# Layers 2 and 3 of a graph network: the first query half attends in two key halves, its first four steps inside the join

## The diff under test

The first query half gets two guards: one over the first four key tiles (part 0) and one over all eight (part 1); the second half keeps one (part 2). Steps 0 to 3 use part 0 and are placed in the join, together with their AV. Before step 4's AV, ScalarE multiplies the sums in PSUM by exp(C1 - C0). Nine steps of a layer have mask and guard added by TensorE in place of four, and VectorE adds no mask. Head bias, layer 3's first scores, values and scans are placed earlier; most WARM items go. The scans of part 0 have a floor of -6.0e4. In layer 1 VectorE splits the probabilities of step 30 in place of step 31.

```diff
-DVE_LOW1 = (3, 7, 10, 13, 17, 21, 25, 28, 31)
+DVE_LOW1 = (3, 7, 10, 13, 17, 21, 25, 28, 30)
-PE_MASK = tuple((layer, s) for layer in (2, 3) for s in (0, 1, T, T + 1))
-DVE_MASK = ((2, 7), (3, 7), (3, 10), (3, 13), (3, 15))
+PE_MASK = tuple((layer, s) for layer in (2, 3) for s in (0, 1, 2, 3, 4, 5, 8, 9, 15))
+PE_WHOLE = (2, 3, 15)
+FIRST = HT
...
-             (10, ("V", 2, 0), ("SC", 2, 0)), (11, ("LN2", 0)), (15, ("SV", 2, 0)), (16, ("SB", 2, 0)))
+             (10, ("V", 2, 0), ("SC", 2, 0)), (11, ("LN2", 0)), (14, ("SV", 2, 0)), (16, ("SB", 2, 0), ("SA", 2, 0), ("V2", 0)),
+             (17, ("WO", 1), ("G", 2, 0, 0, 0), ("G", 2, 0, 1, 0), ("G", 2, 0, 2, 0)))
...
-    put(("WO", 1), ("WARM", 2, 6), ("G", 2, 0, 0, 0), ("G", 2, 0, 1, 0), ("OT", 1), ("WARM", 3, 6))
-    put(("G", 2, 0, 2, 0), ("G", 2, 0, 3, 0), ("WP", 1), ("N2", 0))
...
         if layer == 2:
-            put(("LN", 2, 1), ("RT", 2, 1), ("WARM", 12), ("NR", 2, 1), ("T", 2, 1), ("SA", 2, 0), *g[1][0][0:2], ("V", 2, 1))
-            put(("LN2", 1), ("SC", 2, 1), ("V2", 0), ("WARM", 9), ("SV", 2, 1), ("SB", 2, 1), ("XM", 0), ("XM", 1))
-            put(("WARM", 8), ("N2", 1), *g[0][1], ("V2", 1), *guard[0])
+            put(g[0][0][3], ("C", 2, 0), ("OT", 1), *open_first)
+            step(2, 0)
+            step(2, 1)
+            put(("WP", 1), ("LN", 2, 1), ("RT", 2, 1), ("MC", 2, 2), ("MC", 2, 3), ("AV", 2, 0), ("NR", 2, 1), ("T", 2, 1))
+            step(2, 2)
+            step(2, 3)
+            put(*g[1][0][0:2], ("V", 2, 1), ("LN2", 1), ("SC", 2, 1), ("AV", 2, 1), ("AV", 2, 2), g[1][0][2], ("N2", 1))
+            put(("SV", 2, 1), ("SB", 2, 1), ("AV", 2, 3), ("XM", 0), ("XM", 1), ("V2", 1), *g[0][1])
         else:
-            put(("SC", 3, 0), ("SV", 3, 0), ("SB", 3, 0), ("ELU", 1), ("LN", 3, 1), ("RT", 3, 1), ("V", 3, 0), ("SA", 3, 0))
-            put(("WARM", 6), ("NR", 3, 1), ("T", 3, 1), ("WARM", 2), *g[0][0], ("SC", 3, 1), ("SV", 3, 1), g[1][0][0])
-            put(("SB", 3, 1), *g[0][1], ("V", 3, 1), *guard[0], *g[1][0][1:3])
+            put(*open_first, ("WARM", 8, spare), ("ELU", 1), ("LN", 3, 1), ("RT", 3, 1), ("NR", 3, 1), ("T", 3, 1), ("MC", 3, 2))
+            for s in range(3):
+                step(3, s)
+            put(("SC", 3, 1), ("SV", 3, 1), ("MC", 3, 3))
+            step(3, 3)
+            put(("SB", 3, 1), ("AV", 3, 0), ("AV", 3, 1), ("V", 3, 1), *g[0][1])
+        put(("MB", layer, 4), ("MB", layer, 5), ("WARM", 4, spare), ("C", layer, 1), ("CB", layer, 1))
...
+            beside[15] += [("SC", 3, 0), ("SV", 3, 0)]
+            beside[16] += [("SB", 3, 0), ("V", 3, 0)]
+            beside[17] += [("SA", 3, 0), *g3, ("C", 3, 0)]
...
+            def add_c(bk, part, opens=False):
+                for n in range(HT):
+                    last = pe.matmul(bk[:, tile_cols(n)], c_col[:, part, n:n + 1].to_broadcast([P, P]), ident_h[:],
+                                     start=(opens and n == 0), stop=(n == HT - 1), skip_group_check=True)
+                return last
+            def whole_masked(layer, s):
+                bk = open_masked(layer, s)
+                pe.wait_ge(c_ready, nth("C", layer, part_of(s)))
+                add_c(bk, part_of(s)).then_inc(wk_full, 1)
...
+            def fade_first(layer):
+                act.wait_ge(sink_s, layer - 1)
+                act.activation(fade_gat[:], sink[:], ACT.Exp).then_inc(fade_gat_s, 1)
+                act.wait_ge(fade_gat_s, layer - 1)
+                act.wait_ge(av_done, nth("AV", layer, FIRST - 1))
+                for n in range(HT):
+                    bk, col = acc_place(0, n)
+                    sums = bank[:, bk, col:col + VW]
+                    last = act.activation(sums, sums, ACT.Copy, scale=fade_gat[:, n:n + 1])
+                last.then_inc(first_faded, 1)
...
+                if part == 1:
+                    dve.wait_ge(c_ready, nth("C", layer, 1))
+                    dve.tensor_tensor(sink[:], c_col[:, 1], c_col[:, 0], ALU.subtract).then_inc(sink_s, 1)
...
-                dve.tensor_tensor(zm[:, s % 4], z[:, s % 4], mask_t[:, kt, cols_of(hf)], ALU.add).then_inc(zm_dve, 1)
```

More of the change, by code:

```diff
@@ L55 @@
 DVE_LOW0 = (0, 2, 3, 5, 6)
-DVE_LOW1 = (3, 7, 10, 13, 17, 21, 25, 28, 31)
+DVE_LOW1 = (3, 7, 10, 13, 17, 21, 25, 28, 30)
 EXTRA_S1 = (3, 5, 7, 9, 11, 13)
-PE_MASK = tuple((layer, s) for layer in (2, 3) for s in (0, 1, T, T + 1))
-DVE_MASK = ((2, 7), (3, 7), (3, 10), (3, 13), (3, 15))
+PE_MASK = tuple((layer, s) for layer in (2, 3) for s in (0, 1, 2, 3, 4, 5, 8, 9, 15))
+PE_WHOLE = (2, 3, 15)
+FIRST = HT
+S_FLOOR = -6.0e4
 S1_ROW0, S1_ROW1 = DK, 3 * DH
@@ L77, in block_of, with c_bank, part_of @@
     return j // 2 if u < HEADS else 1
+def c_bank(layer, part):
+    return S2_BANK + (part - 1 if layer == 2 else 2 - part)
+def part_of(s):
+    return 0 if s < FIRST else 1 + s // T
 def make_schedule():
@@ L167, in make_schedule @@
         put(*mid[s])
+        if s == steps - 1:
+            put(("N2", 0))
         if 1 <= s <= steps:
@@ L177, in make_schedule, with step @@
         put(*tail[s])
-    put(("WO", 1), ("WARM", 2, 6), ("G", 2, 0, 0, 0), ("G", 2, 0, 1, 0), ("OT", 1), ("WARM", 3, 6))
-    put(("G", 2, 0, 2, 0), ("G", 2, 0, 3, 0), ("WP", 1), ("N2", 0))
+    def step(layer, s):
+        put(("Z", layer, s), ("ZM", layer, s), ("EXP", layer, s))
     for layer in (2, 3):
         g = [[[("G", layer, hf, t, kh) for t in range(HT)] for kh in range(2)] for hf in range(2)]
-        guard = [[("C", layer, hf)] + [("MB", *at) for at in PE_MASK if at[0] == layer and at[1] // T == hf] +
-                 [("CB", layer, hf)] for hf in range(2)]
+        spare = c_bank(layer, 1)
+        open_first = [("MB", layer, 0), ("MB", layer, 1), ("CA", layer)]
@@ L194, in make_schedule @@
-        steps = 2 * T
[L195 to L200, removed]
-        if layer == 2:
[L202 to L205, removed]
@@ L206, in make_schedule @@
-        for s in range(steps + LAG):
+            put(g[0][0][3], ("C", 2, 0), ("OT", 1), *open_first)
[6 more added lines that the diff above has]
+            put(("SV", 2, 1), ("SB", 2, 1), ("AV", 2, 3), ("XM", 0), ("XM", 1), ("V2", 1), *g[0][1])
+        else:
+            put(*open_first, ("WARM", 8, spare), ("ELU", 1), ("LN", 3, 1), ("RT", 3, 1), ("NR", 3, 1), ("T", 3, 1), ("MC", 3, 2))
[4 more added lines that the diff above has]
+            put(("SB", 3, 1), ("AV", 3, 0), ("AV", 3, 1), ("V", 3, 1), *g[0][1])
@@ new lines, in make_schedule @@
+        put(("MB", layer, 4), ("MB", layer, 5), ("WARM", 4, spare), ("C", layer, 1), ("CB", layer, 1))
+        if layer == 3:
+            put(("AV", 3, 2), ("AV", 3, 3))
+        steps = 2 * T
+        beside = {s: [] for s in range(FIRST, steps + LAG)}
+        left = g[1][0][3:] if layer == 2 else g[1][0]
+        beside[4] += [("SA", layer, 1), *left[:2], g[1][1][0]]
+        beside[5] += [("FD", layer), *left[2:], *g[1][1][1:3]]
+        beside[6] += [g[1][1][3], ("C", layer, 2)]
+        beside[7] += [("MB", layer, T), ("MB", layer, T + 1), ("CB", layer, 2)]
@@ new lines, in make_schedule @@
+        beside[13] += [("MC", layer, steps - 1)]
+        if layer == 2:
+            g3 = [("G", 3, 0, t, 0) for t in range(HT)]
+            beside[11] += [("ELU", 0)]
+            beside[12] += [("LN", 3, 0), ("RT", 3, 0)]
+            beside[13] += [("NR", 3, 0)]
+            beside[14] += [("T", 3, 0)]
+            beside[15] += [("SC", 3, 0), ("SV", 3, 0)]
+            beside[16] += [("SB", 3, 0), ("V", 3, 0)]
+            beside[17] += [("SA", 3, 0), *g3, ("C", 3, 0)]
+        for s in range(FIRST, steps + LAG):
@@ L207, in make_schedule @@
             if s < steps:
-                put(("Z", layer, s), ("ZM", layer, s), ("EXP", layer, s))
-            if s >= LAG:
+                step(layer, s)
+            if s - LAG >= FIRST:
                 put(("AV", layer, s - LAG))
@@ L217 @@
 SCHEDULE = make_schedule()
-ON_WORK_BANKS = ("FOLD", "T", "QK", "QP", "V", "TURN", "S1", "M", "OT", "WO", "SB", "SA", "SC", "FOLD2", "MB")
+ON_WORK_BANKS = ("FOLD", "T", "QK", "QP", "V", "TURN", "S1", "M", "OT", "WO", "SB", "SA", "SC", "FOLD2", "MB", "MC")
 WORK = [item for item in SCHEDULE if item[0] in ON_WORK_BANKS]
@@ L225, in nth @@
     return [x for x in SCHEDULE if x[0] == item[0]].index(item) + 1
-HELD_BANK = {("QK", 0, 1, 0): 3, ("QK", 0, 1, 1): 4,
-             ("SB", 2, 0): 4, ("SB", 2, 1): 7, ("SB", 3, 0): 4, ("SB", 3, 1): 7}
+HELD_BANK = {("QK", 0, 1, 0): 3, ("QK", 0, 1, 1): 4, ("WO", 1): 7,
+             ("SB", 2, 0): 4, ("SB", 2, 1): 7, ("SB", 3, 0): 3, ("SB", 3, 1): 7}
 ROTATED = [item for item in WORK if item not in HELD_BANK]
@@ L255, in nth_masked @@
 def nth_masked(layer, s):
-    same = [x for x in MASKED if (x[1:] in DVE_MASK) == ((layer, s) in DVE_MASK) and x[1:] not in PE_MASK]
+    same = [x for x in MASKED if x[1:] not in PE_MASK]
     return same.index(("ZM", layer, s)) + 1
@@ L355, in build @@
         g_max = sb("g_max", [P, T, 2])
```

(98 more changed lines are left out.)

## The program it belongs to

```python
# layer 2 (h is first scaled per node, projected and layer-normalised; the result is h_prime + residual, then elu)
s1, s2 = h @ a1, h @ a2
e = leaky_relu(s1[:, :, None] + s2[:, None, :], negative_slope=0.2)
e = where(adj > 0, e, -9e15)
h_prime = softmax(e, axis=-1) @ h
# layer 3: the same with Wh = h @ W, no residual inside, no elu
# layer 1, ahead of them: 4-head masked attention, heads joined by  out @ Wo.T + bo
```

## Baseline

| | |
|---|---|
| time, median of 3 | 246.18 us (245.94 to 246.99) |
| profiled execution: time / span | 245.89 us / 244.1 us |
| TensorE products busy | 195.3 us (80%) |
| VectorE busy | 190.6 us (78%) |
| ScalarE busy | 112.7 us (46%) |
| GpSimd busy | 93.9 us (38%) |
| join into layer 2 and its first guard | about 153 to 175 us of the span |
| loop of layer 2 | 175.1 to 201.9 us |
| join into layer 3 and its first guard | 201.9 to 216.5 us |
| loop of layer 3 | 216.5 to 240.0 us |

### Its profile

The page is one execution under the profiler, slowest core; times in us unless marked ns, Lnnn a source line. Parts: engine busy times, 40 slices in busy tenths (PEclk is TensorE's granted clock), DMA queues, the critical chain, the costliest instruction groups (busy, mean ns, idle before and its releaser), DMA issues.

```text
span 244.1 us, 5001 instructions; the slowest of 8 cores (240.9 to 244.1 us)
## 1 busy us (share of the span) xinstructions
PE 195.3 (80%) x1752; PEld 135.6 (56%) x1752; DVE 190.6 (78%) x532; ACT 112.7 (46%) x195; POOL 93.9 (38%) x88
## 2 busy tenths in 40 slices
PE   6755896989788889989998797998469677856883
PEld 6433554667343535646564474665358567545772
DVE  2799499384877759898859959667899958699992
ACT  2454365334066576744645355034346453344540
POOL 4430111112036546759584458040463640007150
PEclk9999799999999999999999889599999997999999
DMA  4997000002302010000000000000000000000011
GB/s 116 256 349 208 0 0 3 0 3 74 59 0 66 3 43 24 1 3 0 4 3 0 0 3 4 0 0 4 0 0 0 3 0 1 3 0 0 0 47 43
DMA packets 7896, 8.07 MB, mean 33 GB/s; under 512 B 1472, under 2 KB 6848, under 8 KB 7872
## 3 DMA queue, kind: packets, MB, share of 16 engines
q1 hardware_dynamic: 7872, 7.75, 10.8%
HBM read 5.65 MB, written 0.52 MB: 25 GB/s over the span
## 4 chain that ended last, share of the span: by engine, by line
PE 36%; DVE 27%; issue 15%; POOL 9%; DMA 4%; ACT 4%; SPq 2%; POOLq 1%; DVEq 0%; ACTq 0%
DVE junk L1210 6%; POOL adj_sb L1460 4%; PE bank L585 4%; PE bank L562 3%; DVE junk_g L1281 3%; PE bank L628 3%; DMA adj_sb<-in_adj 3%; PE bank L629 3%; POOL p_lo L1413 3%; DVE p_lo L1216 3%; PE bank L815 3%; PE bank L680 2%; DVE adj_sb L1318 2%; PE bank L596 2%; DVE mask_a L1198 2%
## 5 line engine op out<-in xcount | busy, mean ns | idle before, releaser
L1413 POOL TENSOR_TENSOR p_lo<-p 128x1024 f16<-128x1024 f32 (+1 forms) x29 | 51.2, 1773 | 58.9 <-ACT p L925 58.9
L925 ACT ACTIVATE p<-bank 128x1024 f32<-128x1024 f32 (+1 forms) x48 | 42.0, 880 | 28.5 <-PE bank L629 17.0
L804 PE MATMUL bank<-v,adj_sb 128*128 128x129 f32 x256 | 33.6, 281 | 10.3 <-ACT adj_sb L966 8.0
L1460 POOL TENSOR_TENSOR adj_sb<-adj_sb,mask_t 128x512 f32<-128x512 f32 x19 | 22.3, 1180 | 40.3 <-DVE adj_sb L1318 39.7
L804 PEld LDWEIGHTS bank<-v,adj_sb 128*128 128x128 f32 x256 | 30.2, 191 | 13.4 <-issue 7.2
L966 ACT ACTIVATE adj_sb<-adj_sb,s_col 128x512 f32<-128x512 f32 x32 | 22.3, 719 | 28.9 <-POOL adj_sb L1460 20.3
L1210 DVE CUSTOM_DVE_ANT_0 junk<-bank,mask_a,mx 128x512 bf16<-128x512 f32 x40 | 29.2, 748 | 5.4 <-PE bank L585 3.6
L1210 DVE CUSTOM_DVE_ANT_0 junk<-bank,mask_a 128x512 bf16<-128x512 f32 x40 | 27.1, 687 | 7.7 <-PE bank L585 6.4
L628 PE MATMUL bank<-mask_t,ident_b 128*128 128x512 bf16 x64 | 24.3, 379 | 3.4 <-issue 2.8
L585 PE MATMUL bank<-st_k,st_q 96*128 96x512 f16 x64 | 23.2, 381 | 3.0 <-DMA st_q<-low_r 1.7
L629 PE MATMUL bank<-st_q,st_k 97*128 97x512 f16 x64 | 24.3, 379 | 0.0
(11 more groups left out here) (168 smaller groups left out, 380.6 us busy)
## 6 DMA issues: line engine op xcount, KB each, us to landing
adj_sb<-in_adj SPq DMA_DIRECT2D x8, 512.0 KB, 10.7
x_sb<-in_x SPq DMA_DIRECT2D x2, 256.0 KB, 4.1
st_k<-high_r SPq DMA_DIRECT2D x4, 128.0 KB, 3.2
st_q<-high_r SPq DMA_DIRECT2D x4, 128.0 KB, 3.4
out<-x_sb SPq DMA_DIRECT2D x2, 256.0 KB, 3.3
w_v<-in_v SPq DMA_DIRECT2D x4, 64.0 KB, 6.9
st_k<-low_r SPq DMA_DIRECT2D x2, 128.0 KB, 3.2
st_q<-low_r SPq DMA_DIRECT2D x2, 128.0 KB, 3.0
```

Source lines behind the costliest of these rows:

```text
L804: last = pe.matmul(bank[:, bk, col:col + VW], p_gat[:, s % 4, tile_cols(n)], values[:, kt], start=first, stop=(kt == T - 1), skip_group_ch ...
L925: act.activation(p32[:, at, 0:width], flat, ACT.Exp, scale=scale).then_inc(exp_done, 1)
L1413: pool.tensor_tensor(p_lo[:, at, cols], p32[:, at, cols], p_hi[:, at, cols], ALU.subtract)\
L1460: pool.tensor_tensor(zm[:, s % 4], z[:, s % 4], mask_t[:, kt, cols_of(hf)], ALU.add).then_inc(zm_pool, 1)
```

## Forecast, written ahead of the run

The prediction took VectorE to bound the kernel where the change acts. Gains of 2.0 + 2.0 + 3.0 + 4.1 + 1.2 = 12.3 us, less 4.3 us, gave 8.0 us net: 238.2 us, range 233.5 to 243.0.

## Timing with the edit

Slower: a run takes 1.4% more time than it did.

| | before | after |
|---|---|---|
| time, median | 246.06 us (4 runs, 245.81 to 246.99) | 249.57 us (4 runs, 249.41 to 249.76) |
| after / before, 95% interval | | 1.0143 (1.0103 to 1.0182) |
| profiled execution: time / span | 245.89 / 244.1 us | 249.76 / 248.0 us |
| TensorE / VectorE busy | 195.3 / 190.6 us | 196.5 / 184.4 us |

The change costs 3.5 us where 8 us less were forecast. The page of after, parts 1 and 2: busy time by engine, and the granted clock in 40 slices.

What follows compares the result with a forecast made beforehand.

Steps and rivals of the forecast that it cites:

- Hoists into drains where TensorE idles: Output projection's bias products and layer 3's value products move into drains where TensorE was said to idle; 2.0 us per join.
- 2.0 us from the second join: Join ahead of layer 3: work hoisted out of it, such as 1.81 us of value products, was to save 2.0 us.
- the rival: Early steps wait at the lower TensorE clock, loops are TensorE-bound, joins lengthen 4 us each: 249 us; slower given 0.09.
- 2.0 us from the first join: Join ahead of layer 2: 2.00 us of bias products hoisted from ahead of the output projection, expected to save 2.0 us.
- 1.5 us from early steps in layer 2: Four steps needing a guard over half the keys move their VectorE sums into layer 2's waits: about 1.5 us.
- 4.1 us from five mask additions less on VectorE: Layers 2 and 3: VectorE's mask additions, 5.5 us, go; third guards and subtractions cost 1.4 us; 4.1 us gained.
- 1.5 us from early steps in layer 3: Four steps needing a guard over half the keys move their VectorE sums into layer 3's waits: about 1.5 us.
- 1.2 us from the last step's mask on TensorE: Last step of layer 2 loses a GpSimd addition of 1.18 us ahead of its exponential; 1.2 us gained.
- 4.3 us taken back for products, scaling and GpSimd's masks: Loss allowed for ten more steps' mask and guard products, ScalarE's four scalings, and GpSimd masking five steps in a row: 4.3 us.
- The other side: Slower case: early steps wait at the lower clock, loops TensorE-bound, joins 4 us longer each, 249 us; slower given 0.09.

## Review

### Why the prediction was wrong

The forecast was 8 us faster, 238.2 us; the kernel went from 246.06 to 249.57 us. The main cause is one scheduling move: layer 3's opening (its first score columns, values, rows, scans and guard) was put between the last value steps of layer 2. With that alone undone and the rest kept, the kernel took 242.9 us, 3.4 us under the kernel before; the second half of layer 2, 19.75 us in the changed kernel, was back at 12.58 us (12.66 before).

- **"Hoists into drains where TensorE idles", 2.0 us from the second join.** This step failed, and it carried the sign. VectorE idled in the drain (the end of a key loop, where only products are left), TensorE did not: in the last 4 us of layer 2 the profile before has VectorE 0.76 us busy and TensorE 3.48 us. The wait was read from the engine that waited, not from the one that was to take the work. Nor was there an input to work on: the transposed tile that the score columns read was ready at 201.1 us, and their products began at 201.65. The engines walk one list in order, so the score columns, whose input ScalarE copies behind step 14's exponential, held up value steps 13 to 15, of which step 13 had its input 4.7 us before it began. With only the score columns left there, the half still took 17.68 us. Whether the copy could have gone ahead of that exponential was not tried; the products that it reads ended at 193.9 us, 2.2 us before it began. The Trainium skill, "PSUM — Partial Sum Buffer", section "Engine vs sequencer instructions", has matmuls start and complete in program order and the other three engines' queues strictly first in, first out; the trace agrees, with 2.0 us of idle TensorE ahead of the score columns.
- **The clock was left out of the sum.** It stood only in the rival, for early steps in the joins. At the end of layer 2, behind the 2.0 us gap, the granted clock went from 1.0 to 0.50, 1.2 GHz, and eight value products took 2.07 us for 1.1. With TensorE's gaps filled by products that nobody reads, the same order took 245.1 us, 4.5 us less; the half itself shortened by 3.0 us. The Trainium skill, "TensorE: Matmul & The Clock Gate", section "What's actually happening", puts it that the throttled state is the default and activity releases it; the filled kernel agrees, with 1.00 from 198 to 202 us where the changed kernel has 0.50.
- **2.0 us from the first join and 1.5 us from early steps in layer 2, with one mask addition less.** Right in direction: from the end of layer 1 to the end of layer 2's first half 35.23 us became 31.45. Single terms of this 3.8 us weren't tried apart.
- **4.1 us from five mask additions less on VectorE, and 1.5 us from early steps in layer 3.** Mostly not there. VectorE's busy time fell by 6.2 us, but four of the five additions stood in layer 3, where no scan or guard waited behind them: they came after the last guard. What sets that layer, as the traces are read here, is the second half's guard, behind all 16 scans; no run tried it alone. With the opening put back and TensorE's gaps filled, it was ready 23.9 us after layer 2's last reciprocal, against 23.2 us before (220.97 - 197.05 and 225.03 - 201.85). The early steps filled waits, and a third guard and the steps themselves used them up; layer 3 as a whole went from 38.3 us to 37.5 in that best kernel, and did not gain in the changed one (38.2).
- **1.2 us from the last step's mask on TensorE.** Nothing: with the opening put back the second half of layer 2 took 12.58 us for 12.66. The last two value steps run together once step 14 is in, and step 14 still waits for GpSimd.
- **4.3 us taken back for products, scaling and GpSimd's masks.** The size of the products, 0.6 us a step, was right at the full clock: the mask products of two steps take 0.59 us and the guard products of three 0.84. What they cost in time is not settled. The scaling costs nothing that can be seen: left out, 249.6 us. With 30 guard products left out the kernel took 247.5 us, but in layer 3 alone, where the value block ran at 2.4 GHz in place of 1.2. GpSimd masks five steps in a row only in the second half of a layer, not in each half; with the opening put back these halves took 12.58 and 9.55 us for 12.66 and 9.74, so no cost of it shows.
- **The other side: "the joins lengthen by 4 us each and little is gained later: 249 us".** That number was met by luck, by another way: the first join got shorter, and one half of one layer lengthened by 7.1 us.

### What to carry to other kernels

Before work is moved into a wait, look at the engine that will do the work, in that window, and at when its inputs are ready in the order of every engine on the way; here products placed ahead of their input delayed all that stood behind them. Where dense products follow a new TensorE gap, price it twice, once for the wait and once for the clock, which may fall behind it. When a hoist fails, undo it alone before judging the rest of the change: here the rest was worth 3.4 us, and 5.6 us with the gaps filled.

### What the runs showed of the hardware

Short gaps stood ahead of the falls of the clock that were looked at here: it was 0.50 in the 4 us behind 2.0 us of idle at the end of layer 2, and 0.78, 0.50 and 0.86 in three windows from 218 to 230 us behind gaps of 2.6 and 0.8 us in layer 3, with the opening put back alone. It doesn't fall every time. With the 30 guard products left out the same 2.6 us gap and 1.0 us more were followed by 1.00 throughout, and cores of one run differ: with the opening put back alone layer 3's first half took 27.96 us on three cores and 30.4 us on two, and the slowest core of that run was one of the two. A filler that does no useful work (26 products of 512 columns) took 2.4 us off the time.
